# Constants prepared in the scan instead of layer 0, setup transfers behind the ring tiles, one transfer for each part of the pair weights

### Which function is being tuned?

```python
# layer 0: second-order 3x3 pooling product; the pairs (c, d) and (d, c) are summed into one weight
x = x + L0(_gn(x))     # p = 3x3 mean pool; y[l,o] = sum_cd p[l,c] * (weight*mask)[o,c,d] * p[l,d] + bias[o]
# layer 1: in_proj, depthwise 3x3, silu, a selective scan in four directions, layer norm, gate,
#          1x1 conv + bn1 + relu, depthwise 3x3 + bn2 + relu, 1x1 conv, squeeze-excite
x = x + L1(_gn(x))
# layers 2 and 3: linear attention without softmax, then a feed-forward with operands rounded to fp8
t = t + attn(_ln_t(t)); t = t + ffn(_ln_t(t))

# what has to be derived from the inputs before its use:
bn(t, g, b, m, v) = (t - m) / sqrt(v + 1e-5) * g + b        # scale and bias per channel, layer 1's end
W1, b1, W2, b2 -> q_mul(...)                                # fp8 weights and biases, layers 2 and 3
```

### Which lines change?

The four arrays of pair weights become one, with the four pieces of a part side by side, so that a part is one transfer instead of four; the sum is written from the staging area into `wsym`. Each of the last four ring tiles is followed by one setup part, the other four come behind the last tile. In the packed setup array the pieces are in another order. VectorE no longer runs `prepare` among the pair products: `first_constants` runs once behind the last one, and the rest goes into the scan, four steps after each masked product but the first. The waits on `setup` are adapted.

```diff
-    ("pair_w", (128, NPAIR * C), F32), ("pair_m", (128, NPAIR * C), F32),
-    ("pair_wt", (128, NPAIR * C), F32), ("pair_mt", (128, NPAIR * C), F32),
+    ("pairs", (128, 4 * NPAIR * C), F32),
...
+        def staged_part(i):
+            at, n = 4 * PARTS[i] * C, (PARTS[i + 1] - PARTS[i]) * C
+            return [staged[:, at + q * n:at + (q + 1) * n] for q in range(4)]
... SyncE
-                for dst, name in ((wsym, "pair_w"), *((b, n) for n, b in staged.items())):
-                    sp.dma_start(pair_part(dst, i), pair_part(w[name], i)).then_inc(ev[f"pair_dma{i % 4}"], 16)
+                cs = slice(4 * PARTS[i] * C, 4 * PARTS[i + 1] * C)
+                sp.dma_start(staged[:, cs], w["pairs"][:, cs]).then_inc(ev[f"pair_dma{i % 4}"], 16)
...
-            for first, last in ((0, 2), (2, 4), (4, 8)):
-                second_factor(next(tiles))
-                for i in range(first, last):
-                    setup_part(i)
-            for n in tiles:
+            rest = list(tiles)
+            for m, n in enumerate(rest):
                 second_factor(n)
+                if m >= len(rest) - 4:
+                    setup_part(m - len(rest) + 4)
+            for i in range(4, 8):
+                setup_part(i)
... TensorE
-                pe.wait_ge(ev["setup"], 2)          # before the scan's turns
+                pe.wait_ge(ev["setup"], 1)
...
             pe.wait_ge(ev["setup_w"], SETUP)
-            pe.wait_ge(ev["setup"], 1)
             layer1()
+            pe.wait_ge(ev["setup"], 2)
             layers23()
... ScalarE
             def layer1_out():
+                act.wait_ge(ev["setup"], 2)
...
-            act.wait_ge(ev["setup"], 1)             # before layer 1
... VectorE, layer0
-                steps = prepare()
                 for n in range(NPAIR):
...
-                    if n >= PREPARE:
-                        for _ in range(3):
-                            next(steps, None)
-                assert next(steps, None) is None
+                first_constants()
... VectorE, flat_scan
+                steps = prepare(own)
                 for c in range(NCH):
...
+                    if c:
+                        for _ in range(4):
+                            next(steps, None)
+                assert next(steps, None) is None
...
+            def first_constants():
+                v.memset(dcol(D_SIG), -float(np.log(PHI_EPS)))
+                own(v.memset(dcol(D_ONE), 1.0))
                 dve.wait_ge(ev["setup_w"], SETUP)
                 for i, n in enumerate(("bn1_v", "bn2_v")):
                     last = v.tensor_scalar(...)
                 last.then_inc(ev["setup_dma"], 1)
+                n = COLS["A_log"]
+                absA = rows(23, 0.5)[:, 0:NT * N]
+                own(v.scalar_tensor_tensor(absA, cols[:, n:n + NT * N], -1.0, cols[:, n:n + NT * N], mul, ALU.max))
+                v.reduce_max(dcol(D_AMAX), absA, AX).then_inc(ev["amax_in"], 1)
... GpSimd, before it clears layer 1's borders
-            pool.wait_ge(ev["pair_wt"], NPC - 1)
-            pool.wait_ge(ev["setup"], 1)
+            pool.wait_ge(ev["wsym_late"], NPC - 2)
+            pool.wait_ge(ev["wsym"], 2)
```

More of the change, by code:

```diff
@@ L166 @@
 PACK = [
[L167 to L171, removed]
+    ("cols", 128, NCOL), ("k_one", 128, 128), ("k_id", 128, 128), ("k_two", 128, 128), ("w_ds", K, E), ("k_ds", K, 128),
+    ("w_in", C, 448), ("w_qkv2", C, 3 * C), ("w_qkv3", C, 3 * C), ("w_xp", 128, 512), ("k_tri", 128, 256), ("k_mark", 128, 4),
+    ("w_dt", 128, 4 * E), ("k_head", C, C), ("w_c1", 128, 2 * 384), ("w_c3", 128, 3 * C), ("w_se1", C, 48), ("w_se2", 48, C),
+    ("w_ff2", C, C), ("w_ff3", C, C), ("w_1_2", C, HID), ("w_2_2", 128, 3 * C), ("w_1_3", C, HID), ("w_2_3", 128, 3 * C),
 ]
@@ L218 @@
 ]
-PREPARE = 26
 PER = 9
@@ L329, in four_layers @@
         dsum, mv, st = tiny[:, 24:40], stats[:, 80:96].rearrange("p (c t) -> p c t", t=2), stats[:, 32:80]
-        staged = {"pair_m": rows(4, 4), "pair_wt": rows(8, 4), "pair_mt": rows(12, 4)}
+        staged = arena[:, 0:4 * NPAIR * C]
         D_S1, D_B1, D_S2, D_B2, D_DSA, D_DSB, D_NSE2, D_B1Q, D_B2Q, D_SIG, D_AMAX = 0, 3, 6, 9, 12, 13, 14, 15, 21, 24, 25
@@ L1355, in layer0 @@
                 dve.wait_ge(ev["pool_rows"], 3)
-                dve.wait_ge(ev["pair_dma0"], 64)
-                first_w, first_m, first_wt, first_mt = (pair_part(b, 0) for b in (wsym, *(staged[n] for n in ("pair_m", "pair_wt", "pair_mt"))))
+                dve.wait_ge(ev["pair_dma0"], 16)
+                part = staged_part(0)
                 for h, cs in halves:
-                    v.tensor_tensor((first_w, first_wt)[h], (first_w, first_wt)[h], (first_m, first_mt)[h], mul).then_inc(ev["pair_wp"], 1)
+                    v.tensor_tensor((pair_part(wsym, 0), part[2])[h], part[2 * h], part[2 * h + 1], mul).then_inc(ev["pair_wp"], 1)
                     dve.wait_ge(ev["p_high"], h + 1)
@@ L1362, in layer0 @@
                 dve.wait_ge(ev["pair_wp"], 2)
-                v.tensor_tensor(first_w, first_w, first_wt, add).then_inc(ev["wsym"], 1)
-                steps = prepare()
+                v.tensor_tensor(pair_part(wsym, 0), pair_part(wsym, 0), part[2], add).then_inc(ev["wsym"], 1)
                 for n in range(NPAIR):
@@ L1473, in layer1_in, with flat_scan @@
                         v.tensor_copy(HS[d:d + N, NCH - 2 - k if odd else k + 1, :], hp[d:d + N, :]).then_inc(ev["h_hv"], 1)
-            def flat_scan():
+            def flat_scan(own):
+                steps = prepare(own)
                 for c in range(NCH):
@@ L1523, in row_norm, with full_scan @@
                     v.tensor_scalar(YS[:, c, :], y_row(c), mv[:, c, 0:1], ln_rs[:, c:c + 1], sub, mul).then_inc(ev["lm_n"], 1)
-            def full_scan():
+            def full_scan(own):
+                for _ in prepare(own):
+                    pass
                 for j in range(NT):
@@ L1705, in prepare @@
                 last.then_inc(ev["setup_dma"], 1)
-                yield
+                n = COLS["A_log"]
+                absA = rows(23, 0.5)[:, 0:NT * N]
+                own(v.scalar_tensor_tensor(absA, cols[:, n:n + NT * N], -1.0, cols[:, n:n + NT * N], mul, ALU.max))
+                v.reduce_max(dcol(D_AMAX), absA, AX).then_inc(ev["amax_in"], 1)
+            def prepare(o):
                 dve.wait_ge(ev["setup_act"], 1)
@@ L1731, in prepare @@
                 o(v.tensor_scalar(dcol(D_NSE2), col("se2_b"), -1.0, None, mul))
[L1732 to L1737, removed]
                 yield
@@ L1763, in symmetric @@
             def symmetric(i):
-                dve.wait_ge(ev[f"pair_dma{i}"], 64)
-                own_a(v.tensor_tensor(pair_part(wsym, i), pair_part(wsym, i), pair_part(staged["pair_m"], i), mul))
+                part = staged_part(i)
+                dve.wait_ge(ev[f"pair_dma{i}"], 16)
+                own_a(v.tensor_tensor(pair_part(wsym, i), part[0], part[1], mul))
                 dve.wait_ge(ev["pair_wt"], i)
-                v.tensor_tensor(pair_part(wsym, i), pair_part(wsym, i), pair_part(staged["pair_wt"], i), add).then_inc(ev["wsym"], 1)
+                v.tensor_tensor(pair_part(wsym, i), pair_part(wsym, i), part[2], add).then_inc(ev["wsym"], 1)
             def layer1():
@@ L1774, in layer1 @@
                 flat = dve.value_load(flag_i[0:1, 0:1], min_val=0, max_val=1)
+                either = [Chain(dve, ev["dve_b"], own.count) for _ in range(2)]
                 with dve.If(flat):
-                    flat_scan()
+                    flat_scan(either[0])
                 with dve.Else():
-                    full_scan()
+                    full_scan(either[1])
+                own.count = either[0].count
                 all_rows(own_a)
@@ L1800, in _ @@
             for i in range(1, NPC):
-                w_pair, m_pair, wt_pair, mt_pair = (pair_part(b, i) for b in (wsym, *(staged[n] for n in ("pair_m", "pair_wt", "pair_mt"))))
-                pool.wait_ge(ev[f"pair_dma{i % 4}"], 64 * (i // 4 + 1))
-                g.tensor_tensor(wt_pair, wt_pair, mt_pair, ALU.mult).then_inc(ev["pair_wt"], 1)
+                part, w_pair = staged_part(i), pair_part(wsym, i)
+                pool.wait_ge(ev[f"pair_dma{i % 4}"], 16 * (i // 4 + 1))
+                g.tensor_tensor(part[2], part[2], part[3], ALU.mult).then_inc(ev["pair_wt"], 1)
                 if i >= 2:
-                    g.tensor_tensor(w_pair, w_pair, m_pair, ALU.mult).then_inc(ev["late_wm"], 1)
+                    g.tensor_tensor(w_pair, part[0], part[1], ALU.mult).then_inc(ev["late_wm"], 1)
                     pool.wait_ge(ev["pair_wt"], i)
                     pool.wait_ge(ev["late_wm"], i - 1)
-                    g.tensor_tensor(w_pair, w_pair, wt_pair, ALU.add).then_inc(ev["wsym_late"], 1)
-            pool.wait_ge(ev["pair_wt"], NPC - 1)
-            pool.wait_ge(ev["setup"], 1)
+                    g.tensor_tensor(w_pair, w_pair, part[2], ALU.add).then_inc(ev["wsym_late"], 1)
+            pool.wait_ge(ev["wsym_late"], NPC - 2)
```

(7 more changed lines are left out.)

### Where does the old version spend its time?

How to read it: one execution, slowest core, us unless ns; L and a number is a source line. 1 busy time by engine, 2 the same in 40 slices (tenths; PEclk the granted TensorE clock), 3 DMA queues, 4 the chain that set the end, 5 groups by cost and what they waited for, 6 DMA issues and landing times.

```text
span 279.5 us, 2861 instructions; the slowest of 8 cores (273.8 to 279.5 us)
## 1 busy us (share of the span) xinstructions
PE 253.8 (91%) x1000; PEld 135.0 (48%) x1000; DVE 175.2 (63%) x379; ACT 84.6 (30%) x184; POOL 47.2 (17%) x36
## 2 busy tenths in 40 slices
PE   5999999999289899999899999996999999978782
PEld 1463444434033343446554688883644348536530
DVE  3978856674199456957964311135899929668654
ACT  4332000000300007847744311123657242072112
POOL 4052066770000021550000000000008200000000
PEclk9999999999879999999999999997999999979977
DMA  6975999999600000000000000000000000000000
GB/s 137 306 185 168 253 279 307 295 326 286 243 4 2 0 0 1 0 0 0 4 0 0 2 0 2 1 6 4 0 0 0 4 0 0 0 2 0 0 1 28
DMA packets 8212, 19.89 MB, mean 71 GB/s; under 512 B 1184, under 2 KB 3584, under 8 KB 8192
## 3 DMA queue, kind: packets, MB, share of 16 engines
q1 hardware_dynamic: 7968, 19.40, 23.8%
q10 hardware_dynamic: 224, 0.25, 0.3%
HBM read 17.88 MB, written 0.98 MB: 67 GB/s over the span
## 4 chain that ended last, share of the span: by engine, by line
PE 69%; DVE 14%; DMA 8%; ACT 4%; issue 2%; SPq 1%; ACTq 0%; DVEq 0%
PE px L568 12%; PE px L616 9%; DMA bkv<-b_kv_dram 7%; DVE ring L1390 4%; PE px L680 4%; PE pc L514 3%; PE px L751 3%; PE pc L727 3%; PE pb L712 2%; PE pa L840 2%; PE pc L675 2%; DMA x<-x_dram 1%; PE px L514 1%; PE px L752 1%; PE pa L692 1%
## 5 line engine op out<-in xcount | busy, mean ns | idle before, releaser
L568 PE MATMUL px<-ring,wsym 128*96 128x512 f32 x144 | 66.6, 606 | 6.9 <-DVE ring L1390 6.1
L568 PEld LDWEIGHTS px<-ring,wsym 128*96 128x96 f32 x144 | 23.6, 166 | 40.5 <-issue 27.0
L1390 DVE TENSOR_TENSOR ring<-rep,ring 128x1024 f32<-128x1024 f32 x12 | 16.6, 1383 | 15.2 <-DMA ring<-pool_dram 15.0
L1413 DVE SCALAR_TENSOR_TENSOR pa<-arena,pack,pa 128x480 f32<-128x480 f32 (+2 forms) x21 | 18.5, 882 | 0.7
L1482 DVE TENSOR_TENSOR ring<-pc,pack 128x512 f32<-128x512 f32 x8 | 5.5, 691 | 18.7 <-PE pc L727 18.7
L1028 ACT ACTIVATE arena<-pack 128x128 f32<-128x128 f32 x6 | 1.9, 387 | 49.7 <-DMA bkv<-b_kv_dram 49.7
L514 PE MATMUL pc<-idle 128*128 128x512 bf16 x46 | 15.6, 487 | 1.3 <-POOL idle L1794 1.3
L616 PE MATMUL px<-arena,ring 128*128 128x512 f32 x32 | 13.9, 592 | 0.0
L1803 POOL TENSOR_TENSOR arena<-arena 128x480 f32<-128x480 f32 (+2 forms) x6 | 8.0, 1339 | 31.5 <-DMA arena<-pair_mt_dram 18.7
L680 PE MATMUL px<-pack,arena 128*128 128x384 f32 x32 | 13.1, 490 | 0.0
L1832 POOL MEMSET arena<- 128x204 f32 x2 | 0.6, 320 | 66.1 <-PE pb L767 66.1
(11 more groups left out here) (313 smaller groups left out, 490.8 us busy)
## 6 DMA issues: line engine op xcount, KB each, us to landing
ring<-pool_dram SPq DMA_DIRECT2D x12, 512.0 KB, 13.0
pack<-pack_dram SPq DMA_DIRECT2D x6, 527.5 KB, 15.2
pool_dram<-pooled SPq DMA_DIRECT2D x6, 128.0 KB, 2.4
wsym<-pair_w_dram SPq DMA_DIRECT2D x3, 240.0 KB, 6.9
arena<-pair_m_dram SPq DMA_DIRECT2D x3, 240.0 KB, 7.3
arena<-pair_wt_dram SPq DMA_DIRECT2D x3, 240.0 KB, 7.3
arena<-pair_mt_dram SPq DMA_DIRECT2D x3, 240.0 KB, 8.0
wsym<-pair_w_dram SPq DMA_DIRECT2D x2, 288.0 KB, 11.9
```

Of the source, the lines that this page charges most:

```text
L568: return mm(px[0:C, h * HL:(h + 1) * HL], wsym[0:n, t * C:(t + 1) * C], slot(t, n)[:, h * HL:(h + 1) * HL], start=(t == 0), stop=(t == NPA ...
L1390: v.tensor_tensor(slot(n), row(rep, block), second, mul).then_inc(ev["pair_pp"], 1)
L1413: own(v.scalar_tensor_tensor(out, src, weight(t), out, mul, add))
```

### What were the times without the change?

| what | value |
|---|---|
| time, median of 3 runs | 281.13 us (281.12 to 282.51) |
| the profiled execution's own time | 281.25 us |
| its span (slowest core, 5) | 279.5 us; the eight cores 273.8 to 279.5 |
| busy, share of the span | PE 91%, DVE 63%, ACT 30%, POOL 17% |
| 17.0 to 52.5 us | PE busy 35.48 of 35.50 us, clock 1.00, DMA share 0.92, 253 GB/s |
| 52.5 to 68.6 us | PE busy 16.10 of 16.10 us, clock 1.00, DMA share 0.99, 317 GB/s |
| 68.6 to 76.4 us | PE busy 2.98 of 7.80 us, clock 0.86, DMA share 0.71 |
| 76.4 to 92.8 us | PE busy 14.35, DVE 15.82 of 16.40 us, clock 0.86 |
| 156.4 to 184.9 us (scan) | PE busy 28.50, DVE 5.53 of 28.50 us |
| median landing: ring tile, setup part, pair weights | 13.0, 15.2, 6.9 to 13.9 us |

### Did it help?

The kernel now needs 3.7% less time.

| | before | after |
|---|---|---|
| median | 281.54 us (4 runs, 281.12 to 282.51) | 270.94 us (4 runs, 270.2 to 272.56) |
| ratio | | 0.9627, 95% interval 0.9575 to 0.9679 |
| the profiled execution's own time | 281.25 us | 271.13 us |
| its span, slowest core | 279.5 us | 269.3 us (eight cores 267.0 to 269.3) |
| layer 0's pair products on TensorE, first to last, by core | 78.7 to 82.3 us, idle in them 4.2 to 7.1 us | 72.1 to 72.4 us, no idle |

The change was timed a second time beside another set of the kernel before: 270.89 against 279.24 us, ratio 0.9711 (0.969 to 0.9732). The kernel before moves more from set to set (281.5, 280.7, 279.2 us) than the changed one.

The account below looks back on a forecast made before the run. TensorE was taken to bound layer 0's pair products once VectorE's stop was gone: 281.1 - 8.8 (pair products) + 0.3 (constants in the scan) = 272.6 us, between 270.5 and 275.5 us.

Parts of the forecast that it names:

- The gap closes and TensorE sets the pace to the end of layer 0: Layer 0's pair products: TensorE's 6.09 us standstill goes; stage ends near 89.5 us instead of 98.3, 8.8 us less.
- The constants between the last products hold the tiles back: Layer 0's pair products: VectorE's constants between the remaining products also delay the last tiles; no separate size given.
- The ring tiles land earlier: Transfer queue in layer 0: ring tiles now stand ahead of most setup bytes and so land earlier; no size given.
- Setup lands near 78 us, needed near 82: Setup transfers behind the last ring tile: about 2.3 MB, some 7 us at 317 GB/s, still in time.
- One transfer a part: no term: Pair weights side by side in one transfer move the same bytes, so nothing is counted for them.
- 0.3 us for the constants in the scan: Scan: some 5 us of moved short operations fit VectorE's 18.7 us idle over eight masked products; 0.3 us counted.
- The other way round: Setup lands after 95 us, clock falls, steps behind masked products add 5 us to TensorE's path: 284 us; slower 0.02.
- 1.74 us a tile: TensorE's pair products after 71.58 us: ten tiles at 10.46/6 = 1.74 us each, 17.4 us.

### Why was the prediction right, and where it was not?

The forecast was 272.6 us, between 270.5 and 275.5; measured were 270.94 us (ratio 0.9627, 0.9575 to 0.9679) and, beside another set of the kernel before, 270.89 us (0.9711, 0.969 to 0.9732). The main cause of the gain: VectorE no longer prepares constants inside layer 0's stream of pair products, where it stopped for setup transfers that were still in the queue. In the slowest core of the kernel before it stood 5.08 us for the last of eight transfers and 2.09 us for ScalarE, with only 3 us of lead (it ended a tile 3 us before TensorE had used up all that was ready); TensorE stood still 6.09 us, then ran four matmuls in 3.58 us instead of 1.88, and waited 0.86 us once more. All of that is gone: its pair products take 72.2 us instead of 81.3.

The stop and the short operations of the constants share that cost, and what each costs depends on VectorE's lead. With the stop cut to 1.3 us and all else as before, the kernel took 277.3 and 278.0 us, beside 280.7. With the stop and the operations both out of the stream, and the setup transfers in their old order, it took 272.9 us; the pair weights were joined in that run, which changed nothing when it was done alone. What follows the pair products took 181.2 us before and 181.1 after, so nothing was gained there.

- **The gap closes and TensorE sets the pace to the end of layer 0.** Forecast: ten more tiles of 1.74 us and one selection, 8.8 us less, end at 89.5 us. Right: 81.3 - 72.2 = 9.1 us in the slowest core, end at 88.19 us. With the new order of the transfers alone, the constants left in place, the kernel took 286.2 us, slower than before by 2.0% (1.35 to 2.73%), as VectorE then waited 13.74 us for setup.
- **The constants between the last products hold the tiles back.** Right for the order of transfers that the kernel before has, and not beyond it. There the last products came 0.86 us late for TensorE in the slowest core. With the stop cut to 1.3 us they came 2.19 us late in six of the eight cores, since VectorE took 13.0 us for its last eight products with the operations between them and 9.2 us without. With the new order they cost TensorE nothing: stand-ins for all the short operations, without their wait, put back among the products of the changed kernel left TensorE with no idle time, at 271.8 against 270.9 us, intervals overlapping. The sum gave the step no price of its own, since it counted TensorE's work and not VectorE's.
- **The ring tiles land earlier.** Right. VectorE's lead at tile 26 is 8 us instead of 3 in the slowest cores. With the constants out of the stream TensorE needs little of it: with the old order of the transfers put back, a late ring tile made it stand still 0.3 to 1.5 us in four cores and not at all in the other four, and the kernel took 272.9 us.
- **Setup lands near 78 us, needed near 82.** In the slowest core it had landed by 78.5 us and was read at 80.4. In three other cores it had not landed when VectorE came to it: VectorE waited 0.8 to 0.9 us, until 81.5 to 82.2 us. The margin of 4 us was not there. It cost nothing, because VectorE then had another 3.65 us or more to wait for TensorE.
- **One transfer a part: no term.** Right: alone, on the kernel before, 0.9994 (0.9966 to 1.0022), at 5187 packets instead of 8212. The Trainium skill ("DMA: Bandwidth & Descriptors", "Rules for kernel authors") advises to coalesce small transfers and names 64 KB as the size under which one pays mostly overhead; the pieces here were of 144 to 336 KB, above that size, and joining four of them gained nothing that this run can show.
- **0.3 us for the constants in the scan.** It was 0.0: the scan took 29.66 us, before 29.67. VectorE's idle time there fell from 18.7 to 14.4 us, and TensorE waited for none of it.
- **The other way round** (setup after 95 us, the steps on TensorE's path, 284 us) did not come about: no core read setup later than 82.2 us, and the scan grew by nothing.

The forecast's 1.74 us a tile holds at the full clock, and the changed kernel kept it: its granted clock is 1.00 through the whole stage. In the kernel before it was 0.50 (1.2 GHz) and 0.63 in the 3.8 us after the standstill and 1.00 from 81.5 us on. The Trainium skill ("TensorE: Matmul & The Clock Gate", "What's actually happening") describes a gate that lets through half of the 2.4 GHz when the engine was idle lately. The trace agrees: the 0.50 stands right behind 6.09 us in which TensorE did nothing.

The forecast missed by 1.7 us. In the two profiled executions the spans of the slowest cores differ by 10.2 us, and 8.5 were forecast. Of the difference, 0.3 us is the pair products (9.1 and not 8.8) and 0.3 us the constants in the scan. Another 0.95 us is no term of the forecast: the first product started that much earlier in the slowest core after than in the slowest before (16.00 and 16.95 us), 0.65 us of it because the input had landed earlier (4.13 and 4.78 us). That looks like the luck of which core was the slowest, since over all eight cores the mean start is the same, 16.36 and 16.34. The difference between the medians is 10.6 us in one comparison and 8.4 in the other, and what varies is the kernel before. In its one trace the cores' standstill of TensorE differs from 3.6 to 6.1 us; whether that also moves its medians from set to set was not examined.

### What carries over to other kernels?

A producer's lead is the quantity to read: when it ends a tile, and when the consumer comes to it. Work between the products costs nothing as long as the lead lasts; of a longer wait, what exceeds the lead comes through, and with it the lower clock behind it. Here 7.8 us from the end of tile 26 to the next product, and 1.2 us for that product, less 3.0 us of lead make 6.0 us; TensorE stood still 6.09. So put first what has to wait for nothing, and move a wait for late transfers to where the engine would stand idle anyway, before moving the transfers: here the move of the transfers alone cost 2%, the move of the constants with the old order of the transfers gained 2.9%, and both together gained 2.9% in one comparison and 3.7% in the other.

One count over all transfers of a setup makes the first reader wait for the last of them, also where it reads only the first: waiting for three of the eight cut VectorE's stop from 7.8 to 1.3 us. And a wait attributed to another engine (2.09 us for ScalarE) may be that engine's own queue of work behind the same transfer.

### What did the runs show of the hardware?

With the kernel before whose wait for setup was shortened, TensorE's gap of 2.13 us (one of 0.47 us stood some six microseconds ahead of it) was followed by a lower granted clock. The gap itself was still at 1.00; the lower clock came after work had begun again (columns as in the tables by stage above: stretch, length, busy time of PE, PEld, DVE, ACT and POOL, granted clock, DMA share, GB/s):

```profile
75.93:78.06 2.13, 0.00 (x1) 0.00 (x0) 1.28 (x2) 0.00 (x0) 0.00 (x0) 1.00 0.38 154
78.06:80.00 1.94, 1.94 (x4) 0.71 (x5) 1.80 (x6) 0.00 (x0) 0.00 (x0) 0.71 0.03 11
80.00:82.00 2.00, 2.00 (x4) 0.83 (x3) 1.90 (x7) 0.00 (x0) 0.00 (x0) 0.50 0.00 0
82.00:84.00 2.00, 2.00 (x5) 0.65 (x4) 1.93 (x8) 0.00 (x0) 0.00 (x0) 0.93 0.00 0
```

With the changed kernel whose setup transfers had their old order, a gap of 1.52 us was followed by the full clock:

```profile
76.20:78.00 1.80, 1.80 (x5) 0.73 (x6) 1.80 (x2) 0.00 (x0) 0.00 (x0) 1.00 0.03 11
```

Nor does the length of a gap decide it alone. With the shortened wait TensorE had a gap of 2.19 us ahead of its last products in six cores. Behind it the next four matmuls took 1.96 us in core 1 (first line) and 3.34 us in core 5 (second line), which had no other gap in the stage:

```profile
85.86 1.96 PE L568 MATMUL px<-ring,wsym 128*96 128x512 f32 x4 [2.19 <-DVE rep L1393]
...
85.90 3.34 PE L568 MATMUL px<-ring,wsym 128*96 128x512 f32 x4 [2.19 <-DVE rep L1393]
```

The granted clock was 0.61 and then 0.56 in the 4.1 us behind that gap in core 5, and 1.00 in the other five cores. These are single traces; what makes the difference was not tested.
